# Zero-padding the 64- and 32-wide TensorE products of a fused image tower to the whole 128 x 128 array

**Profile.** The page is one execution under the profiler, slowest core; times in us unless marked ns, Lnnn a source line. Parts: engine busy times, 40 slices in busy tenths (PEclk is TensorE's granted clock), DMA queues, the critical chain, the costliest instruction groups (busy, mean ns, idle before and its releaser), DMA issues.

```text
span 12361.9 us, 263881 instructions
## 1 busy us (share of the span) xinstructions
PE 11555.1 (93%) x70396; PEld 8975.2 (73%) x70396; DVE 10243.6 (83%) x42179; ACT 7855.1 (64%) x17926; POOL 8371.1 (68%) x8196
## 2 busy tenths in 40 slices
PE   3999999999999999999999999999999999999999
PEld 2777777777777777777777777777777777777777
DVE  6888888888888888888888888888888888888883
ACT  2666666666666666666666666666666666666665
POOL 0667666676676676676776766766767667667676
PEclk6999999999999999999999999999999999999999
DMA  2556555555555565555555555655555555555554
GB/s 65 154 166 174 150 166 166 156 170 163 160 171 156 164 173 152 167 168 152 170 162 161 171 156 163 175 150 168 162 156 171 158 161 172 151 166 170 156 166 135
DMA packets 1651836, 1975.58 MB, mean 160 GB/s; under 512 B 336238, under 2 KB 1125870, under 8 KB 1649902
## 3 DMA queue, kind: packets, MB, share of 16 engines
q1 hardware_dynamic: 1387950, 1418.48, 39.0%
q0 software_dynamic: 262144, 537.40, 16.3%
HBM read 1881.20 MB, written 73.40 MB: 158 GB/s over the span
## 4 chain that ended last, share of the span: by engine, by line
PE 69%; ACT 10%; DVE 9%; issue 6%; DMA 4%; SPq 1%; ACTq 0%; DVEq 0%
PE bank L1006 18%; PE bank L1042 11%; PE bank L1029 7%; PE bank L1016 6%; ACT bank L1253 4%; PE bank L889 4%; PE bank L993 3%; DMA moving<-keyspace 3%; PE bank L936 3%; PE bank L970 2%; PE bank L1066 2%; PE bank L1060 2%; PE bank L1058 2%; ACT decay L1194 2%; ACT weight L1260 2%
## 5 line engine op out<-in xcount | busy, mean ns | idle before, releaser
L817 POOL DMA_INDIRECT gath<-in_table_dram,rowsT x8192 | 8370.9, 1022 | 3960.4 <-issue 2456.6
L1260 ACT ACTIVATE weight<-bank 128x512 f32<-128x512 f32 x4096 | 2442.5, 596 | 3172.6 <-PE bank L1016 3155.7
L1006 PE MATMUL bank<-weight,rowtab 128*128 128x256 f32 x16384 | 4248.5, 381 | 0.0
L1006 PEld LDWEIGHTS bank<-weight,rowtab 128*128 128x128 f32 x16384 | 3110.3, 191 | 750.6 <-issue 27.3
L1253 ACT ACTIVATE bank<-bank,seventeen 128x512 f32<-128x512 f32 x4096 | 2714.5, 663 | 14.6 <-PE bank L1016 11.6
L1042 PEld LDWEIGHTS bank<-spread,gath 128*128 128x128 f32 x16384 | 2162.5, 193 | 135.4 <-issue 13.8
L1042 PE MATMUL bank<-spread,gath 128*128 128x96 f32 x16384 | 2114.1, 273 | 0.0
L1029 PE MATMUL bank<-moving,pick_b 96*128 96x512 bf16 x4096 | 1583.2, 387 | 476.4 <-ACT bank L1253 400.7
L1016 PE MATMUL bank<-moving,pick_b 96*128 96x512 bf16 x4096 | 1557.6, 380 | 41.5 <-DMA moving<-keyspace 40.8
L1572 DVE TENSOR_TENSOR_SCAN decay<-decay,wide 128x256 f32<-128x256 f32 x2048 | 1238.7, 670 | 0.3
L1029 PEld LDWEIGHTS bank<-moving,pick_b 96*128 96x128 bf16 x4096 | 420.3, 103 | 914.3 <-ACT bank L1253 768.1
(11 more groups left out here) (257 smaller groups left out, 16932.7 us busy)
## 6 DMA issues: line engine op xcount, KB each, us to landing
rowtab<-in_tableD_dram SPq DMA_DIRECT2D x2048, 256.0 KB
wide<-states SPq DMA_DIRECT2D x512, 512.0 KB
moving<-keyspace SPq DMA_DIRECT2D x4096, 64.0 KB
gath<-in_table_dram,rowsT POOLq DMA_INDIRECT x8192
moving<-keyspace SPq DMA_DIRECT2D x4096, 32.0 KB
pix<-in_x_dram SPq DMA_DIRECT2D x504, 256.0 KB
keyspace<-split SPq DMA_DIRECT2D x256, 256.0 KB
out_dram<-acc SPq DMA_DIRECT2D x64, 64.0 KB
```

The costliest lines, as they stand in the source:

```text
L817: pool.indirect_dma_start(out=gath[:, u % RING, j, :], out_offset=None, in_=table, in_offset=bass.IndirectOffsetOnAxis(ap=rowsT[k][:, col: ...
L1006: mm(dense_ps[:, 0:TOK], rowtab[:, r, s % 2 * 2 + half, :], weight[s % 2][:, half * TOK:(half + 1) * TOK], start=(s % 16 == 0 and half == ...
L1260: ins = af(weight[s % 2][:], zd_ps[s % 2][:], ACT.Exp, scale=-1.0)
```

**Old kernel.**

| | before |
|---|---|
| time, median of 3 | 12402.95 us |
| span of the profiled execution | 12361.9 us |
| PE busy | 11555.1 us (93%), 70396 matmuls |
| PEld busy | 8975.2 us (73%) |
| DVE busy | 10243.6 us (83%) |
| ACT busy | 7855.1 us (64%) |
| POOL busy | 8371.1 us (68%) |
| mean granted TensorE clock | 0.985 |
| chain that ended last | PE 69%; ACT 10%; DVE 9%; issue 6%; DMA 4% |
| longest waits of PE, in total | for ACT L1253 400.7 us in 767 waits, for DVE L1583 72.5 us |
| weight loads (PEld), mean | 128x128 f32 about 193 ns, 64x64 132 ns, 128x64 126 ns, 128x32 108 ns |

**Reference program.**

```python
h = tok(x)                                # layernorm, 16 pixels attended per token, 64 channels
h = h + attn(layernorm(h))                # xz = h @ W_in.T (64 -> 256), scans over 16 states, gate, out
x = layernorm(h)                          # ffn, for each image:
q = (x @ Wq).reshape(b, n, 8, 64) * 64 ** -0.5
k = einsum('bnhk,bnhkd->bnhd', kv_scores, keys_table[ind])      # 16 picks per token and head
v = einsum('bnhk,bnhkd->bnhd', kv_scores, values_table[ind])
sim = einsum('bihd,bjhd->bhij', q, k)     # 64 channels contracted, causal mask added
out = einsum('bhij,bjhd->bhid', softmax(sim), v)
return h + out.reshape(b, n, 512) @ Wo
```

**Change tried.** Every product that contracted 64 partitions or wrote 64 or 32 output partitions is made 128 by 128. The 64-row operands (`w_in`, `w_sim`, `wq_ffn`, `turned`, `xTs`, `xT`, `qT`) become 128 partitions high, with zeros below, written once ahead of the loop; `wo_ffn` gets zeros in rows 0 to 63. The head's key and value tile `kvh` is now used whole, with zeros on the other side. Transposes of 64 columns read 128 (the next 64 are a neighbour's or zeros) and write 128 output partitions; the x_dbl product has its 32 weight columns padded to 128. ScalarE's copies still read and write 64 partitions.

```diff
-                    last = pe.transpose(misc[0:C, 256 + t * P:256 + (t + 1) * P], nrm[:, t, :], ident[:])
+                    last = pe.transpose(misc[:, 256 + t * P:256 + (t + 1) * P], nrm_wide[:, t * C:t * C + P], ident[:])
...
                         last = mm(scan_ps[:, j * TOK:(j + 1) * TOK], w_in[:, j * INNER:(j + 1) * INNER],
-                                  turned[0:C, :], start=True, stop=True)
+                                  turned[:], start=True, stop=True)
...
-                    mm(misc[0:2 * STATE, TOK:2 * TOK], wx_cols[:, RANK:RANK + 2 * STATE], uz[:, 0, :],
+                    mm(misc[:, TOK:2 * TOK], wx_cols[:, RANK:RANK + INNER], uz[:, 0, :],
...
-                        last = pe.transpose(big_b[0:C, t * P:(t + 1) * P], nrmb[:, t, :], ident[:])
+                        last = pe.transpose(big_b[:, t * P:(t + 1) * P], nrmb_wide[:, t * C:t * C + P], ident[:])
...
-                    mm(att_ps[0:C, 0:TOK], wq_ffn[:, h * C:(h + 1) * C], xT[ka][:], start=True, stop=True)
+                    mm(att_ps[:, 0:TOK], wq_ffn[:, h * C:h * C + P], xT[ka][:], start=True, stop=True)
                     for t in range(TILES):
-                        mm(att_ps[:, 384 + t * C:384 + (t + 1) * C], kvh[C:P, t * P:(t + 1) * P],
-                           wo_ffn[C:P, h, :], start=True, stop=True)
+                        mm(att_ps[:, 384 + t * C:384 + (t + 1) * C], kvh[:, t * P:(t + 1) * P],
+                           wo_ffn[:, h, :], start=True, stop=True)
                 if stage == 3:
                     pe.wait_ge(vo_copied, n + 1)
-                    mm(att_ps[:, 0:P], qT[:, 0:P], kvh[0:C, 0:P], start=True, stop=False)
+                    mm(att_ps[:, 0:P], qT[:, 0:P], kvh[:, 0:P], start=True, stop=False)
                     mm(att_ps[:, 0:P], ident_b[:], causal_b[:], start=False, stop=True)
-                    mm(att_ps[:, P:3 * P], qT[:, P:TOK], kvh[0:C, :], start=True, stop=False)
+                    mm(att_ps[:, P:3 * P], qT[:, P:TOK], kvh, start=True, stop=False)
                     mm(att_ps[:, 2 * P:3 * P], ident_b[:], causal_b[:], start=False, stop=True)
...
+                for half in (w_in[C:P, :], w_sim[C:P, :], wq_ffn[C:P, :], wq_ffn[0:C, PK_HEADS * C:], turned[C:P, :],
+                             xTs[C:P, :], xT[0][C:P, :], xT[1][C:P, :], qT[C:P, :], wx_cols[:, RANK + 2 * STATE:],
+                             nrm_wide[:, TILES * C:], nrmb_wide[:, TILES * C:]):
+                    step(v.memset(half, 0.0))
+                step(v.memset(wo_ffn[0:C, :, :], 0.0))
```

More of the change, by code:

```diff
@@ L429, in build @@
         lnq_s = sb("lnq_s", [C, 2])
-        w_in = sb("w_in", [C, 2 * INNER])
-        wx_cols = sb("wx_cols", [INNER, RANK + 2 * STATE])
+        w_in = sb("w_in", [P, 2 * INNER])
+        wx_cols = sb("wx_cols", [INNER, RANK + INNER])
         bdt = sb("bdt", [INNER, 1])
@@ L436, in build @@
         wout = sb("wout", [P, 2, C])
-        wq_ffn = sb("wq_ffn", [C, PK_HEADS * C])
+        wq_ffn = sb("wq_ffn", [P, PK_HEADS * C + C])
         wo_ffn = sb("wo_ffn", [P, PK_HEADS, C])
@@ L448, in build @@
         nbias_g = sb("nbias_g", [P, 2])
-        w_sim = sb("w_sim", [C, 2 * PK_HEADS * KEYS])
+        w_sim = sb("w_sim", [P, 2 * PK_HEADS * KEYS])
         pix = sb("pix", [P, N * TOK])
@@ L462, in build @@
         newt = sb("newt", [P, TILES * N + TILES])
-        nrm = sb("nrm", [P, TILES, C])
-        turned = sb("turned", [C + 1, TOK])
+        nrm_wide = sb("nrm_wide", [P, (TILES + 1) * C])
+        nrm = nrm_wide[:, 0:TILES * C].rearrange("p (t c) -> p t c", c=C)
+        turned = sb("turned", [P, TOK])
         qs = sb("qs", [P, TILES, C + HEADS])
@@ L508, in build @@
         newtb = sb("newtb", [P, TILES])
-        nrmb = sb("nrmb", [P, TILES, C])
-        xTs = sb("xTs", [C, TOK])
+        nrmb_wide = sb("nrmb_wide", [P, (TILES + 1) * C])
+        nrmb = nrmb_wide[:, 0:TILES * C].rearrange("p (t c) -> p t c", c=C)
+        xTs = sb("xTs", [P, TOK])
         sim = sb("sim", [P, TILES, 2, PK_HEADS, KEYS])
@@ L545, in build @@
         acc = [sb(f"acc{k}", [P, TILES, C]) for k in range(2)]
-        xT = [sb(f"xT{k}", [C, TOK]) for k in range(2)]
+        xT = [sb(f"xT{k}", [P, TOK]) for k in range(2)]
         moving = [sb(f"moving{k}", [96, 2 * TOK], BF16) for k in range(KEY_RING)]
@@ L551, in build @@
         kvg = sb("kvg", [P, TOK])
-        qT = sb("qT", [C, TOK])
+        qT = sb("qT", [P, TOK])
         vo = sb("vo", [P, TILES, C])
@@ L681, in _ @@
                     (wkv_raw, wkvT), (lnkv_s[:], lnkv), (wq_raw, wqT), (lnq_s[:], lnq),
-                    (proj_raw, projE), (w_in[:], w_inT), (wx_rows, w_x[0:RANK, :]),
-                    (wx_cols[:], w_xT), (wdt, w_dtT), (bdt[:], b_dt), (alog, a_log),
+                    (proj_raw, projE), (w_in[0:C, :], w_inT), (wx_rows, w_x[0:RANK, :]),
+                    (wx_cols[:, 0:RANK + 2 * STATE], w_xT), (wdt, w_dtT), (bdt[:], b_dt), (alog, a_log),
                     (dskip[:], d_skip), (wglob, w_global.rearrange("(k p) m -> p k m", p=P)),
@@ L687, in _ @@
                     (wout[:], w_outT.rearrange("(k p) m -> p k m", p=P)),
-                    (wqpk, wq_pkT), (pkk, pk_keysT), (wq_ffn[:], w_q),
+                    (wqpk, wq_pkT), (pkk, pk_keysT), (wq_ffn[0:C, 0:PK_HEADS * C], w_q),
                     (wo_ffn[C:P, :, :], w_o.rearrange("(h d) c -> d h c", d=C)),
@@ L904, in first @@
                     for t in range(TILES):
-                        last = mm(misc[:, 256 + t * 72:328 + t * 72], turned[:, t * P:(t + 1) * P], wq[:],
+                        last = mm(misc[:, 256 + t * 72:328 + t * 72], turned[0:C + 1, t * P:(t + 1) * P], wq[:],
                                   start=True, stop=True)
@@ L910, in first @@
                     for t in range(TILES):
-                        last = mm(misc[:, 128 + t * C:128 + (t + 1) * C], turned[:, t * P:(t + 1) * P],
+                        last = mm(misc[:, 128 + t * C:128 + (t + 1) * C], turned[0:C + 1, t * P:(t + 1) * P],
                                   proj[:], start=True, stop=True)
@@ L1132, in prepare @@
                 for j in range(2):
-                    af(w_sim[:, j * 512:(j + 1) * 512], (sums_ps, big_b)[j][0:C, :], ACT.Copy).then_inc(w_act, 1)
+                    af(w_sim[0:C, j * 512:(j + 1) * 512], (sums_ps, big_b)[j][0:C, :], ACT.Copy).then_inc(w_act, 1)
             def turn_copy(a, n):
@@ L1211, in second @@
                     act.wait_ge(turnb_ready, a + 1)
-                    af(xTs[:], big_b[0:C, 0:TOK], ACT.Copy).then_inc(turnb_copied, 1)
+                    af(xTs[0:C, :], big_b[0:C, 0:TOK], ACT.Copy).then_inc(turnb_copied, 1)
                 if name[0] == "s":
@@ L1221, in second @@
                         wait(act, slot_step, seen(a + (-2), f"a{PK_HEADS - 1}.0"))
-                    af(xT[ka][:], xTs[:], ACT.Copy).then_inc(xT_ready, 1)
+                    af(xT[ka][0:C, :], xTs[0:C, :], ACT.Copy).then_inc(xT_ready, 1)
                 if name == "wg":
@@ L1286, in attention @@
                     act.wait_ge(slot_step, seen(a, f"a{q}.0"))
-                    af(qT[:], att_ps[0:C, 0:TOK], ACT.Copy, scale=C ** -0.5)
+                    af(qT[0:C, :], att_ps[0:C, 0:TOK], ACT.Copy, scale=C ** -0.5)
                     af(vo[:].rearrange("p t c -> p (t c)"), att_ps[:, 384:512], ACT.Copy).then_inc(vo_copied, 1)
@@ L1370, in prepare @@
                 step(v.memset(wkv[:], 0.0))
-                step(v.memset(turned[C:C + 1, :], 1.0))
+                for half in (w_in[C:P, :], w_sim[C:P, :], wq_ffn[C:P, :], wq_ffn[0:C, PK_HEADS * C:], turned[C:P, :],
[3 more added lines that the diff above has]
+                step(v.memset(wo_ffn[0:C, :, :], 0.0))
                 step(v.memset(ones64, 1.0 / C))
@@ L1392, in prepare @@
                 settle()
+                step(v.memset(turned[C:C + 1, :], 1.0))
                 step(v.memset(wkv[C:P, 2 * C:2 * C + 1], 1.0 / C))
@@ L1518, in first @@
                         after(step(v.tensor_tensor(p4[:, :, 0:w, :], p4[:, :, 0:w, :], p4[:, :, w:2 * w, :], ALU.add)))
-                    mark["pv1"] = step(v.tensor_tensor(nrm[:], p4[:, :, 0, :], p4[:, :, 1, :], ALU.add))
+                    mark["pv1"] = step(v.tensor_tensor(nrm, p4[:, :, 0, :], p4[:, :, 1, :], ALU.add))
                 if name == "pv2":
                     done("pv1")
-                    nh = nrm[:].rearrange("p t (h d) -> p (t h) d", d=D)
+                    nh = nrm_wide[:, 0:TILES * C].rearrange("p (m d) -> p m d", d=D)
                     v.tensor_tensor(nh, nh, den[:].unsqueeze(2).to_broadcast([P, TILES * HEADS, D]),
```

**Outcome.** Faster: a run takes 3.4% less time than it did.

| | before | after |
|---|---|---|
| time, median | 12401.81 us (4 runs, 12387.99 to 12414.53) | 11975.02 us (4 runs, 11956.97 to 11981.82) |
| span of the profiled execution | 12361.9 us | 11980.0 us |
| PE busy | 11555.1 us | 11034.8 us |
| span less PE busy | 806.8 us | 945.2 us |
| mean granted TensorE clock | 0.985 | 0.981 |

The ratio is 0.966, with a 95% interval of 0.9644 to 0.9675: 427 us less. TensorE's busy time fell by 520 us and its idle time rose by 138 us; the difference, 382 us, is that of the two profiled spans.

What follows compares the result with a forecast made beforehand. TensorE, busy 93% of the span, was taken to set the pace. Gaps of 270 + 205 = 475 us in stages 3 and 0 plus 130 us elsewhere made about 600 us; three quarters, 450 us, gave 11950 us, range 11780 to 12200.

Steps and rivals of the forecast that it cites:

- That TensorE's stream sets the time: Whole kernel: TensorE, busy 93% of the span, sets the pace, so what shortens its stream mostly shortens the time.
- The gaps at the borders: Around products using half the array: gaps of 0.53 us at stage 3, about 0.4 at stage 0, 512 times each.
- the 0.4 us that were forecast: Stage 0: takes 1.16 us where its records need 0.83; with a gap at its entry about 0.4 us, 205 us in all.
- 130 us for the smaller groups: L970, transposes L874 and L961, products L918 and L927: two borders each, put at 0.2 us a time, 130 us.
- Three quarters of it reach the end: Of about 600 us off TensorE's stream, 450 us shorten the time; ScalarE's L1253, VectorE and written order hold back the rest.
- Padding is free in the stream, and longer loads hide: Padded products: no extra columns streamed, longer weight loads hide behind matmuls, memsets ahead of the loop cost a few us.
- The slower way: Gaps are not borders and stay; about 1700 records load 60 to 85 ns longer, unhidden: about 12510 us; slower, chance 0.04.

**Why the prediction was right.**

The prediction was 11950 us, with a range of 11780 to 12200 us; the measured time is 11975.02 us. The main cause of the 427 us is that TensorE stopped switching between part of its array and the whole of it: each switch left a gap of 0.11 to 0.15 us in its stream, and the work on one image had dozens. With stage 3 (the scores of queries and keys) alone put back on 64 rows, in the changed kernel, the time rose by 217 us to 12191.78 us, half of the gain. With only the first product of stage 0 (a head's queries) put back to 64 columns, on 128 rows, it rose by 97 us to 12072.02 us. In the kernel before, with its 64-row products kept as they were and only put next to each other, so that two of four switches in stage 3 fell away, the time fell by 152 us to 12252.69 us; the same order in the changed kernel, where there is nothing to switch, gave 36 us. And 64-row products in a row follow each other as closely as 128-row ones, 0.11 us from start to start with 64 streamed columns. So it is the passages and not the products on 64 rows that were slow. The Trainium skill, TensorEngine Tiling (Array Packing), Key Properties, has that changing the tiling mode drains TensorE. This case's trace agrees: the weight load of stage 3's second mask waited 0.33 us on average behind a 64-row product and waits 0.03 us behind a 128-row one. The other groups were not put back one by one; their share rests on the sums over the traces below.

- **That TensorE's stream sets the time** was right. Its busy time fell by 520 us and the profiled span by 382 us.
- **The gaps at the borders, some 600 us of stream, 475 us of them in stages 3 and 0.** Right in kind, too large in size: busy time fell by 520 us. The sums over the whole trace take, for each group of PE's timeline, its start to the next group's start less the idle time shown. They give 652 us before and 421 us after for stage 3, 597 and 476 us for stage 0, and 57 us less for the products ahead of them (L1006), where the gap on entry stood: together 408 us in place of 475 us. Where nothing else waits, stage 0 gains the 0.4 us that were forecast (from the start of L1006 to what follows stage 0 it took 2.12 us on 64 rows and takes 1.73 us now). But in 129 places it now waits for VectorE's `acc`, 68.6 us in place of 6.3 us.
- **130 us for the smaller groups.** This term was too large: by the same sums it is about 92 us. The transposes L874 and L961, 256 pairs at an assumed 0.2 us, gained nothing (59.1 us before, 59.8 us after). The similarity product L970 gained 42 us, and the pixel products L889, which often stand behind it, 24 us; the inner products L918, L923 and L927 gained 26 us together.
- **Three quarters of it reach the end.** About right: by the profiled spans 382 of 520 us are 73%, by the median times 427 of 520 us are 82%, and of stage 3 alone it was 217 of 276 us, 79%. That the forecast of 450 us came as near as it did to 427 us is in part luck: the stream gave less than the 600 us forecast, and by the median times a larger share of it arrived. The forecast named ScalarE's exponents as what light slots wait for; that wait did not grow (400.7 us before, 392.4 us after). The 138 us of new idle time went mostly to other waits: 62 us for `acc`, 40 us for the `moving` transfers, 17 us of issue, 13 us for the scan. That TensorE's gaps had covered them is argued from the traces; no run tested it.
- **Padding is free in the stream, and longer loads hide.** Right as far as the rows show: the load of stage 0's first product went from 132 to 193 ns, all weight loads together from 8975.2 to 9154.4 us, and yet the product behind it starts after 0.47 us in place of 0.57 us. The granted clock is 0.981 in place of 0.985, near its upper level, 2.4 GHz, in both.
- **The slower way**, gaps that stay while loads lengthen, 12510 us, did not come about: the gaps went away, as the 0.53 us less from L1006 to the next L1029 around a stage 3 show (2.22 us before, 1.69 us after).

**What to carry to other kernels.**

Where TensorE sets the pace, look at the spacing of starts in its timeline, not at busy times: a row of like products shows the price of one, and what a stretch takes beyond it is a gap. Products that use 64 rows, or 64 or 32 output partitions, scattered among whole-array ones, paid for each passage here. Fill them with zeros up to the whole array, or, where that can't be done, put them next to others of the same shape. The shape matters: in the kernel before, stage 0's 64x64 product was followed at once by one on 64x128, both on part of the array, and still the second one's weight load waited 0.39 us and its start came after 0.57 us, where it comes after 0.47 us now. A product on 65 or 96 partitions showed no such gap (L905, on 65 rows in both kernels, starts 0.11 us after the whole-array record ahead of it, and its four records take 0.43 us), so only what fits half the array is worth padding, and of that not the transposes, as the next section tells.

**What the runs showed of the hardware that was not expected.**

- Transposes of 64 columns (L874, L961, 128 rows, 64 output partitions) stand among whole-array products without a gap: the pair takes 0.22 us with 64 columns and with 128. The first product of stage 0, an ordinary one with 64 output partitions, took 0.30 us more when it was put back, and the kernel 97 us. The Trainium skill, TensorEngine Tiling (Array Packing), Gotcha 2, has column tiling and the f32 transpose mode exclude each other on trn2; that would fit, as such a transpose then would not change the tiling, but no run here tells whether that is the reason.
- A 256-column f32 product right behind a bf16 mask takes 0.49 us to the next start, behind an f32 product 0.44 us. Putting the masks together in the changed kernel brought the time from 11975.02 to 11939.11 us. What makes the 0.05 us was not tried.
